# A graph network of two layers: layer 1's pipeline five steps long, the one-hot last in VectorE's turn, the block table read ahead

### Which function is being tuned?

```python
def layer0(x, src, dst):
    h = leaky_relu(concat([x[dst], x[src] - x[dst]]) @ W1 + b1, 0.01)
    h = leaky_relu(h @ W2 + b2, 0.01)
    return segment_sum(h, dst)

def layer1(x, src, dst):                       # self loops are added to src, dst
    z = (x @ W).reshape(N, 4, 64)
    a_src, a_dst = sum(z * att_src, -1), sum(z * att_dst, -1)
    logits = leaky_relu(a_src[src] + a_dst[dst], 0.2)
    ex = exp(logits - segment_max(logits, dst)[dst])
    alpha = ex / (segment_sum(ex, dst)[dst] + 1e-16)
    return segment_sum(z[src] * alpha[:, :, None], dst).mean(heads) + bias

x = layernorm(x + layer0(x, src, dst))
x = layernorm(x + layer1(x, src, dst))
```

### What does the change do?

In layer 1 the stages from the destination products on lag one step more, so the pipeline has five steps and one-hots in three buffers (two before). VectorE's turn now ends with the one-hot; TensorE's turn begins with the first sums, then has the destination products of the step before, the second sums, and the transposes last; ScalarE's turn is ordered anew. In both layers the next group's entry of the block table is read into a register in each turn (`peek`) and no longer at the head of each group. In layer 0 `h2` lies in a PSUM bank, and the eight transposes go to one bank and are copied in one operation. `Mx` and small tiles move to make room.

```diff
-        S = sb("S", [P, 4 * TG, P], bf16)
+        S = sb("S", [P, 5 * TG, P], bf16)
...
-        h2 = Yf[:, 3 * TG * D:4 * TG * D]
+        h2 = ps[1][:, :]
...
-                {"rel": 0, "S": 0, "stp": 0, "sts": 0, "ad": 0, "adx": 1, "zz": 1,
-                 "lz": 1, "dw": 1, "w": 1, "sf0": 1, "sf1": 2, "y0": 2, "y1": 2, "U0": 2, "U1": 2, "nz": 3,
-                 "nl": 3, "np": 3, "mnew": 3, "dd": 3, "e": 3, "mb": 3, "tm": 3, "old": 3, "acc": 4}]
+                {"rel": 0, "S": 0, "stp": 0, "sts": 1, "ad": 1, "adx": 2, "zz": 2,
+                 "lz": 2, "dw": 2, "w": 2, "sf0": 2, "sf1": 3, "y0": 3, "y1": 3, "U0": 3, "U1": 3, "nz": 4,
+                 "nl": 4, "np": 4, "mnew": 4, "dd": 4, "e": 4, "mb": 4, "tm": 4, "old": 5, "acc": 5}]
...
+            def steps(self, l, i, turn, arrive=None):
+                eng = self.eng
+                apart(eng)
+                with eng.Fori(0, GS) as r:
+                    g = i * GS + r
+                    b0 = eng.snap(self.first, min_val=0, max_val=NB - 1)
+                    b1 = eng.snap(self.last, min_val=0, max_val=NB - 1)
+                    if arrive is not None:
+                        arrive(g)
+                        apart(eng)
+                    with eng.Fori(b0, b1 + 1) as b:
+                        k = Turn(eng, l, eng.snap(g + b), r, b)
+                        k.peek = lambda: eng.reg_mov(self.ahead, self.block(g + (AHEAD + 2)))
+                        turn(k)
+                    eng.reg_mov(self.first, b1)
+                    eng.reg_mov(self.last, self.ahead)
...
             # layer 1, VectorE's turn
+                    if k.has(3):
+                        at = tiles.back(3 - t)
+                        k.after("w", 3)
+                        weigh(k, 0, at)
+                    if k.has(0):
+                        k.peek()
+                    if k.has(5):
+                        ab = acc[:, ds(blocks1.back(5 - t), 1), :, :].rearrange("p b h d -> p (b h) d")
+                        k.after("e", 5)
+                        v.tensor_tensor(ab, ab, ee[:, 0, :].unsqueeze(2).to_broadcast([P, H, D + 1]), ALU.mult
+                                        ).then_inc(m["old"], 1)
+                    if k.has(3):
+                        weigh(k, 1, at)
+                    if k.has(5):
+                        k.after("old", 5)
+                        k.after("tm", 5)
+                        v.tensor_tensor(ab, ab, Tm[:, :, :], ALU.add).then_inc(m["acc"], 1)
                     if k.has(2):
...
+                        k.after("ad", 2)
                         v.tensor_reduce(adx[:, :, :],
...
+                    if k.has(0):
+                        places(k, half)
+                    if k.has(4):
+                        k.after("mnew", 4)
                         v.tensor_tensor(dd[:, 0:1, :], mb, mnew[:, :].unsqueeze(1), ALU.subtract)
                         v.tensor_tensor(dd[:, 1, :], nz[:, 2, :], mnew[:, :], ALU.subtract).then_inc(m["dd"], 1)
                     if k.has(0):
+                        k.after("sf1", 3)
+                        onehot(k, (k.sn % 3) * TG)
...
             # layer 1, TensorE's turn
-                if k.has(2):
-                    k.after("tm", 4)
+                if k.has(3):
+                    k.after("tm", 5)
                     sums(k, 0)
+                if k.has(1):
+                    dests = adp[:, ds(pe_blocks.back(1 - max(k.tail, 0)), 1), :, :].rearrange("p b k h -> p (b k h)")
+                    k.after("adx", 2)
+                    k.after("sts", 1)
+                    for t in range(TG):
+                        last = t_.matmul(ps[2][:, t * 3 * H:(t + 1) * 3 * H], ST[:, t, :], dests,
+                                         start=True, stop=True)
+                    last.then_inc(L[1]["ad"], 1)
+                if k.has(3):
+                    sums(k, 1)
                 if k.has(0):
                     k.after("S", 0)
                     k.after("sts", 1)
                     o = ps[0][:, :].bitcast(bf16)
-                    hot = S[:, ds((k.sn % 2) * TG, TG), :]
+                    hot = S[:, ds((k.sn % 3) * TG, TG), :]
                     for t in range(TG):
                         last = t_.transpose(o[:, t * P:t * P + P], hot[:, t, :], identb[:, :])
                     last.then_inc(L[1]["stp"], 1)
-                if k.has(2):
-                    sums(k, 1)
-                if k.has(0):
-                    dests = adp[:, ds(k.b, 1), :, :].rearrange("p b k h -> p (b k h)")
-                    k.after("adx", 1)
-                    k.after("sts", 0)
-                    for t in range(TG):
-                        last = t_.matmul(ps[2][:, t * 3 * H:(t + 1) * 3 * H], ST[:, t, :], dests,
-                                         start=True, stop=True)
-                    last.then_inc(L[1]["ad"], 1)
+                    pe_blocks.push(k.b)
+                    k.peek()
...
             # layer 1, ScalarE's turn
+                    if k.has(1):
+                        k.after("stp", 1)
+                        a_.copy(ST[:, :, :], ps[0][:, :].bitcast(bf16).rearrange("p (t n) -> p t n", t=TG)
+                                ).then_inc(m["sts"], 1)
+                    if k.has(0):
+                        k.peek()
+                    if k.has(3):
+                        ends(k, 1, 3)
                     if k.has(2):
-                        ends(k, 1, 2)
+                        k.after("dw", 2)
+                        k.after("y1", 3)
+                        a_.activation(wb[:, :, :], dw[:, :, :], ACT.Exp).then_inc(m["w"], 1)
+                    if k.has(4):
+                        k.after("dd", 4)
                         a_.activation(ee[:, :, :], dd[:, :, :], ACT.Exp).then_inc(m["e"], 1)
...
+                    if k.has(2):
+                        ends(k, 0, 2)
```

More of the change, by code:

```diff
@@ L101, in build @@
         dw = sb("dw", [P, TG, H])
[L102 to L106, removed]
+        few = sb("few", [P, 8 * H + 2 + TG // 2])
+        nz = few[:, 0:3 * H].rearrange("p (a h) -> p a h", h=H)
+        mnew = few[:, 3 * H:4 * H]
+        dd = few[:, 4 * H:6 * H].rearrange("p (a h) -> p a h", h=H)
+        ee = few[:, 6 * H:8 * H].rearrange("p (a h) -> p a h", h=H)
+        warm = few[:, 8 * H:8 * H + 2]
+        rel = few[:, 8 * H + 2:8 * H + 2 + TG // 2].bitcast(bf16)
         Tm = sb("Tm", [P, H, D + 1])
@@ L213, in tails @@
         def tails(eng, l, turn):
-            for k in range(4):
+            for k in range(max(LAGS[l].values())):
                 turn(Turn(eng, l, STEPS + k, tail=k))
@@ L250, in apart, with __init__, block @@
             eng.sem_inc(idle, 1)
[L252 to L269, removed]
+        class Walk:
+            def __init__(self, eng, name):
+                self.eng = eng
+                self.first, self.last, self.ahead = [eng.alloc_register(f"{name}_{x}") for x in ("first", "last", "ahead")]
+                eng.reg_mov(self.first, 0)
+                eng.reg_mov(self.last, self.block(AHEAD + 1))
+                eng.reg_mov(self.ahead, 0)
+            def block(self, at):
+                return self.eng.value_load(Bt[0:1, ds(at, 1)], min_val=0, max_val=NB - 1)
+            def steps(self, l, i, turn, arrive=None):
[14 more added lines that the diff above has]
+                    eng.reg_mov(self.last, self.ahead)
         @block.sync
@@ L502, in hv, with places @@
                 return ap[:, h * 4:(h + 1) * 4, :]
-            def onehot(k, half, buf):
+            def places(k, half):
                 k.after("S", 1)
@@ L507, in onehot @@
                                 ALU.subtract).then_inc(L[k.l]["rel"], 1)
+            def onehot(k, buf):
                 k.after("rel", 0)
@@ L549, in turn0 @@
                 return turn
-            first0 = first_block(dve, "first0")
+            walk0 = Walk(dve, "walk0")
             def steps0(i, q, half):
                 dve.wait_ge(dst_in[half], (q + 1) * 16)
-                steps(dve, 0, i, first0, turn0(half))
+                walk0.steps(0, i, turn0(half))
                 dve.sem_inc(fredge_flatd, 1)
@@ L559, in _ @@
             dve.sem_inc(fredge_flatd, 2)
-            for n in (2, 4, 5, 6, 7):
+            dve.wait_ge(s["rc"], 2 * NU)
+            for n in (1, 2, 4, 5, 6, 7):
                 link(v.memset(ps[n][:, :], 0.0))
@@ L615, in _ @@
             link(v.tensor_copy(adp[:, :, 0, :], adst[:, :, :]))
[L616 to L621, removed]
+            rest = edge_flat[:, 0:NB * H].rearrange("p (b h) -> p b h", h=H)
+            link(v.tensor_tensor(rest, adst[:, :, :], adp[:, :, 0, :], ALU.subtract))
+            link(v.tensor_copy(adp[:, :, 1, :], rest))
+            link(v.tensor_tensor(adp[:, :, 2, :], rest, adp[:, :, 1, :], ALU.subtract))
             for h in range(H):
@@ L624, in _ @@
             dve.wait_ge(x_out, 16 * NCH)
+            link(v.tensor_tensor(Mx[:, :, :], Mx[:, :, :], adst[:, :, :], ALU.add))
```

(110 more changed lines are left out.)

65 lines of the change are left out of this document (19 added, 46 removed).

### What does the profiler show before the change?

One profiled execution on the slowest core, in us unless ns is written; L12 is line 12 of the kernel. 1 busy time (PEld: TensorE's weight loads), 2 busy tenths in 40 slices (PEclk: granted clock), 3 DMA queues, 4 the chain that ended last, 5 costly groups with the idle time before them and its releaser, 6 DMA issues.

```text
span 8758.5 us, 204204 instructions
## 1 busy us (share of the span) xinstructions
PE 6085.6 (69%) x46823; PEld 4729.2 (54%) x46824; DVE 5775.6 (66%) x13889; ACT 3930.2 (45%) x10077; POOL 6090.3 (70%) x6281
## 2 busy tenths in 40 slices
PE   6777777777777777775466666666666666666667
PEld 5656566656666656664344444444444444444446
DVE  5555555555555555555577777777777777777777
ACT  4444444444444444443344444444444444444443
POOL 4777777777777777774777767677676767767650
PEclk8888888888888888886789899898998989999898
DMA  3111111111111111112111111111111111111110
GB/s 100 40 40 40 40 40 40 40 40 40 40 40 40 40 40 40 40 40 37 29 30 29 28 27 27 27 27 28 26 27 27 27 27 28 28 27 27 27 22 15
DMA packets 276883, 301.80 MB, mean 34 GB/s; under 512 B 169511, under 2 KB 173108, under 8 KB 276566
## 3 DMA queue, kind: packets, MB, share of 16 engines
q0 software_dynamic: 200704, 265.33, 16.2%
q1 hardware_dynamic: 74082, 32.92, 1.6%
q10 hardware_dynamic: 2068, 3.20, 0.1%
HBM read 286.33 MB, written 16.30 MB: 35 GB/s over the span
## 4 chain that ended last, share of the span: by engine, by line
POOL 31%; issue 23%; DVE 22%; PE 14%; DVEq 4%; ACTq 2%; POOLq 2%; ACT 2%; DMA 0%; SPq 0%
POOL big L406 31%; PE ps L993 6%; DVE S L509 6%; PE pu L979 4%; DVE state L709 2%; POOLq L397 2%; DVE rowA L658 1%; DVE rel L506 1%; DVE rowD L663 1%; DVE Y L690 1%; DVEq L725 1%; ACT ST L1197 1%; DVE zz L730 1%; ACTq L258 1%; DVE mnew L750 1%
## 5 line engine op out<-in xcount | busy, mean ns | idle before, releaser
L406 POOL DMA_INDIRECT big<-x_dram,idx x3136 | 3100.6, 989 | 1362.5 <-issue 968.2
L406 POOL DMA_INDIRECT big<-q_dram,idx x3136 | 2988.6, 953 | 1042.5 <-issue 1042.5
L979 PE MATMUL pu<-Y,S 128*128 128x265 f32 x7856 | 2141.4, 417 | 740.8 <-DVE Y L690 733.8
L979 PEld LDWEIGHTS pu<-Y,S 128*128 128x128 f32 x7856 | 1491.7, 200 | 1031.3 <-issue 784.5
L690 DVE TENSOR_TENSOR Y<-big,ps 128x1040 f32<-128x1040 f32 x982 | 1210.5, 1233 | 659.0 <-ACT ps L1201 572.5
L509 DVE TENSOR_TENSOR S<-ps,rel 128x1024 f32 x978 | 1197.9, 1225 | 222.1 <-DVE rel L506 221.6
L1098 ACT COPY ST<-ps 128x512 bf16<-128x512 bf16 x978 | 538.2, 586 | 1494.7 <-PE ps L871 1493.0
L885 PE MATMUL pu<-rowX,S 128*128 128x192 bf16 x3936 | 588.8, 285 | 854.0 <-SPq L330 677.8
L546 DVE TENSOR_TENSOR Y<-Y,rowX 128x512 f32<-128x512 f32 x491 | 340.7, 694 | 1140.5 <-ACT rowX L1110 1139.3
L885 PEld LDWEIGHTS pu<-rowX,S 128*128 x3936 | 395.8, 102 | 1013.5 <-issue 923.3
L993 PE MATMUL ps<-identb,S 128*128 128x128 bf16 x3912 | 548.9, 231 | 526.3 <-DVE S L509 525.7
(11 more groups left out here) (176 smaller groups left out, 8477.0 us busy)
## 6 DMA issues: line engine op xcount, KB each, us to landing
big<-q_dram,idx POOLq DMA_INDIRECT x3136
big<-x_dram,idx POOLq DMA_INDIRECT x3136
rowD<-dst_dram SPq DMA_DIRECT2D x196, 32.0 KB
x_dram<-big SPq DMA_DIRECT2D x7, 483.0 KB, 6.6
idx<-srcT_dram SPq DMA_DIRECT2D x98, 32.0 KB, 1.8
dstc<-dstT_dram SPq DMA_DIRECT2D x98, 32.0 KB
q_dram<-state SPq DMA_DIRECT2D x2, 1536.0 KB, 9.7
out<-big SPq DMA_DIRECT2D x6, 448.0 KB
```

The costliest lines, as they stand in the source:

```text
L406: nc.gpsimd.indirect_dma_start(o, None, x_dram if l else q_dram, bass.IndirectOffsetOnAxis(ap=idx[:, half, t:t + 1], axis=0)).then_inc(gat ...
L979: last = t_.matmul(bank, Sf[:, t, :], Y[:, t, :], start=(t == 0), stop=(t == 7))
```

### What were the times without the change?

| | before |
|---|---|
| median of 3 runs | 8759.15 us (8752.98 to 8767.5) |
| profiled execution, its time | 8760.28 us |
| its span | 8758.5 us |
| mean granted TensorE clock | 0.876 of full speed |
| busy: PE, DVE, ACT, POOL | 69%, 66%, 45%, 70% |
| layer 0's steps, about | 150 to 4180 us |
| layer 1's steps, about | 4320 to 8640 us |
| GpSimd's gathers in layer 1 waited for VectorE's weighting L690 | 394.3 us, 251 times, longest 10.1 |
| GpSimd's gathers in layer 0 waited for another engine | none |

### Did it help?

Faster: a run takes 4.6% less time than it did.

| | before | after |
|---|---|---|
| median | 8760.34 us (8 runs, 8749.52 to 8768.61) | 8357.54 us (8 runs, 8350.01 to 8363.97) |
| ratio | | 0.9541, 95% interval 0.9531 to 0.9551 |
| span of the profiled execution | 8758.5 us | 8360.2 us |
| layer 0's gathers, start of first to start of last | 89.1 to 4032.1: 3943 us | 89.0 to 4003.2: 3914 us |
| layer 1's gathers, the same | 4120.8 to 8495.2: 4374 us | 4093.0 to 8139.1: 4046 us |

The forecast was 9020 us. The kernel became 4.6% faster. Of the about 398 us between the two spans 328 lie in layer 1 while GpSimd gathers, 42 behind its last gather and 29 in layer 0.

A forecast was written before the change was run, and what follows sets the result against it. The prediction took VectorE's serial loop in layer 1 to bound the kernel: 8759 us plus 279 (196 for the longer step, 83 after maxima) gives 9038, shaded to 9020 us, range 8760 to 9120.

The forecast's parts named there:

- Layer 1's step sets the end: In layer 1 GpSimd waited 394.3 us for VectorE's weighting, so VectorE's step, about 7.65 us, 489 of them, sets the end.
- Taking ScalarE's copy and exponential out of the loop: In layer 1, removing both from VectorE's loop alone saves up to 1.3 us a step, the wait before the weighting.
- One serial loop: Layer 1, from one one-hot's end to the next: 8.05 us, 0.4 more than now, so 489 x 0.4 = +196 us.
- 83 us, since the reduction waits for slow first sums after each maxima: Layer 1: first sums take 3.89 us, not 2.06, after 49 maxima; the reduction now waits, about 1.7 x 49 = +83 us.
- The strongest way to the other side: TensorE's turn gap hides behind transposes and one-hot, the loop falls to 7.1 us, about 8570 us; faster had chance 0.17.
- GpSimd's idle time limits the gain: In the faster case, about 8570 us, GpSimd's idle time is the limit of the gain.
- Layer 0 does not change: In layer 0 GpSimd's gathers wait for nobody, so shorter or longer steps there change nothing as long as its pace holds.

### Why was the prediction wrong?

The forecast was 9020 us, slower than before; measured were 8357.54, 4.6% faster. The main cause of the gain: in layer 1 a step of VectorE went from 7.65 us to 6.1 to 6.4 us in seven of ten steps (in the mean from 7.69 to 6.63), since a whole turn now lies between its one-hot and what it waits for: the exponential and the small products no longer stand behind the transposes of the one-hot just made, but behind those of the one a turn earlier. The time from the first to the last of layer 1's gathers fell by it from 4374 to 4046 us, 328 of the 398 us that the profiled execution became shorter. The gain ends where GpSimd's gathers set the pace: they waited 394.3 us for VectorE before and 10.7 after.

In what follows, a turn is one pass of an engine's loop over the steps; the sums are TensorE's products with `S`, the small products those with `ST`, which the reduction `adx` on VectorE reads; a maxima stands at the head of every 8 groups.

- *Layer 1's step sets the end.* Right. With a quarter of layer 1's gathers left out the kernel before lost only 38 us of 8764.
- *Taking ScalarE's copy and exponential out of the loop is worth up to 1.3 us a step.* Right in kind: the wait before the weighting fell from 1.31 to 0.18 us. With the exponential moved ahead of the copy, and nothing else changed, the kernel before took 8558 us, so this wait alone was worth half of the gain.
- *One serial loop from the one-hot through transposes, TensorE's turn gap, the first sums and the small products to the reduction, 8.05 us.* This is the step that failed. The sum put the reduction behind the small products of the same turn. The table of lags in the diff has `"ad": 1` and `"adx": 2`: the products lag one step, the reduction two, so a reduction reads products that TensorE made a turn earlier, as it did before (`"ad": 0`, `"adx": 1`). In the trace after, the reduction starts at 5531.24 us and that turn's small products at 5533.27. With this lag alone taken back the loop was real: the reduction stood 1771 us behind idle time of VectorE, 1486.2 of it put down to the small products, and the kernel took 9992 us. Even for that loop the forecast was short, 8.05 against 10.3 us: TensorE's gap before the first sums was 1.91 us, not 1.25, and behind the gap its granted clock was 0.58 of full, so that the sums took 3.51 us in place of 2.06.
- *83 us, since the reduction waits for slow first sums after each maxima.* Wrong with the same step: the sums took 3.90 us there, 3.89 before, and the reduction ran in their midst. Slow sums do cost VectorE time, but elsewhere and not after a maxima alone: its weighting waited 136.8 us in 194 pieces for sums, and 104 of the 118 steps that took over 6.9 us had first sums of over 2.6 us.
- *The strongest way to the other side was a hidden turn gap of TensorE, 8570 us.* The right side by the wrong mechanism. The gap was not hidden, it stands at 1.8 us before the first sums; it is off VectorE's loop.
- *GpSimd's idle time limits the gain.* Right as a limit. Layer 1's gathers were issued almost without a wait for VectorE, 4046 us for 3136 of them in place of 4374. With a quarter of them left out of both kernels, one run each, the change was worth 462 us (8725.56 to 8263.15) and not 403, so the limit took about 60 us.
- *Layer 0 does not change.* Nearly so, but by luck: its gathers took 3914 us in place of 3943, and behind this small difference stand two larger ones that the prediction did not have. With `h2` back in SBUF the changed kernel took 8560 us, 202 more, and its layer 0 gathers took 4109.5 us: 195 more than with `h2` in PSUM, but also 166 more than before, where `h2` lay in SBUF as well. So the rest of the change lengthened layer 0's gathers by 166 us, and `h2` in PSUM won back 195. The cause is two VectorE operations with both inputs in SBUF. With `h2` put back, 733 of the 3136 gathers began while one of them ran and took 1.20 us in the mean, the others 0.95, which gives some 187 of the 195 us. Before, only 419 began so, 254 of them in the last 0.15 us of the operation, where they were not held (0.94 us); the 419 took 1.01 us in the mean. What moved the two operations against the gathers was not tested alone; the transposes' copy, now one of 1.01 us in place of two, stands ahead of them.

The Trainium skill, page "SBUF — State Buffer", section "Who interferes with whom", states that a VectorE instruction with two SBUF inputs contends with a GpSimd instruction that reads SBUF, and that one with at most one SBUF input, outside the modes that take both ports, does not. By this rule `h2` in PSUM frees both operations, if a gather, whose row numbers `idx` lie in SBUF, counts as such a reader. The traces agree: 1.20 us in the mean for the gathers that began within these operations with `h2` in SBUF, 0.94 with `h2` in PSUM.

The early read of the block table is a small part: without it the changed kernel took 8405 us, 48 more. Whether the longer lag would give the whole gain with the old order of the turns is open; the new order without it loses 14% against the kernel before.

### What carries over to other kernels?

In a software pipeline, write down for each wait on the loop the turn in which its producer runs, from the lags and not from the order of the lines; a lag of one more than the producer's takes a wait off the loop, whatever stands ahead of the producer in its turn, as long as the producer's engine keeps the pace. When the engine that paced a kernel gets faster, look for the next limit, here the engine that issues the gathers, and for what its operations can now hold back there. Where GpSimd issues gathers back to back, try to keep one input of VectorE's long two-input operations in PSUM; here it was worth 202 us.

### What did the runs show of the hardware?

- An indirect gather's issue took 0.94 us with 0.30 us before the next. With `h2` in SBUF, one that began while VectorE ran a 0.69 us operation on two SBUF tiles took up to 1.47 us, the longer the more of the operation was left: 1.08 us in the mean with about 0.3 us left, 1.31 with 0.5. One that began in its last 0.15 us or in its first 0.04 us was not held. With one of the two inputs in PSUM, 653 gathers began within such operations, and none was held.
- The register work between TensorE's turns leaves it idle about 1.25 us before a turn's first matmul in the kernel before, and mostly 1.6 to 2.0 us in the changed one, where each turn also reads the block table; the load itself is 0.30 us of it. VectorE does the same work while its engine is busy: its load at 5528.4 us fell within a weighting that ran from 5528.26 for 1.24 us, and before the weighting that follows a one-hot of 1.23 us it stood idle 0.18 us or nothing.
- Idle gaps of TensorE can cost twice. With one step less in the pipeline it stood idle 1.67 and 1.91 us in a step of 10.3, and the sums behind the second gap ran at a granted clock of 0.58 and took 3.51 us. In the changed kernel, of 312 first sums behind gaps of 1.0 to 2.0 us, 121 took over 2.6 us, all behind gaps of 1.5 us and more; others behind gaps as long did not, as those at 5531.38 us, behind 1.81 us, which ran at 1.00, 2.4 GHz, and took 2.06 us. In the kernel before none of 314 first sums behind gaps of 1.0 to 1.4 us was slow. After a maxima, with TensorE idle for 4.31 us (5.08 before) just ahead of the sums, the clock was 0.50, 1.2 GHz, and the sums took 3.90 us (3.89).
